# Expert layers of a fused audio block: half-array first-layer products, biases by one-row products, outputs copied by ScalarE, gated sums shared by three engines

### What is the reference?

```python
scores = _layernorm(agg, ln_gamma, ln_beta).reshape(M, HEADS, NUM_EXPERTS).mean(1)
topk_s, topk_i = jax.lax.top_k(scores, TOP_K)
w = jax.nn.softmax(topk_s, axis=-1)
out = jnp.zeros_like(x)
for ei in range(NUM_EXPERTS):
    g = jnp.where(topk_i == ei, w, 0.0).sum(-1)
    hh = jax.nn.gelu(x @ W1[ei] + b1[ei], approximate=False)
    out = out + g[..., None] * (hh @ W2[ei] + b2[ei])
```

### What does the change do?

First-layer products use the 64 features alone, on two halves of the array's rows: the two batches of a pair lie in `pairs` (rows 0 to 63 and 64 to 127), W1 is held twice, and b1 is the Gelu's bias. Round order becomes pair, expert, batch of the pair. The columns are no longer copied to `xT` a second time. The second bias is accumulated in PSUM by a product of one row of ones with one row of b2 before each output product. ScalarE, not VectorE, copies the outputs out of PSUM, two rounds later. In the tail ScalarE scales experts 0 and 1 by the gates tile by tile, GpSimd scales experts 2 and 3 in wide products, and VectorE runs both gating chains one after the other and then adds wide tiles. The spread step moves from round 19 to 21, and the exponentials that ScalarE makes between rounds from 23, 27, 29 to 25, 29, 31.

```diff
-        SPREAD = 19
-        NEAR_EXP, MID_EXP, LATE_EXP = 23, 27, 29
+        SPREAD = 21
+        NEAR_EXP, MID_EXP, LATE_EXP = SPREAD + 4, SPREAD + 8, SPREAD + 10
+        SLOTS_OF_HID = 4
+        UPPER, LOWER = slice(TOP, NT), slice(0, TOP)
+        def round_of(n):
+            return n // (2 * EX), n % (2 * EX) // 2, n % 2
...
 # GpSimd
+            def weigh(e, t):
+                pool.tensor_tensor(yexp[0:P, t, e, :], yexp[0:P, t, e, :], bc(gate[0:P, t, e], 2, [P, t.stop - t.start, D]),
+                                   ALU.mult).then_inc(pool_weighed, 1)
+            pool.wait_ge(gates_ready, 1)
+            weigh(3, UPPER)
+            weigh(2, UPPER)
+            pool.wait_ge(pool_weighed, 2)
+            pool.tensor_tensor(yexp[0:P, UPPER, 3, :], yexp[0:P, UPPER, 3, :], yexp[0:P, UPPER, 2, :], ALU.add).then_inc(pool_weighed, 1)
+            pool.wait_ge(gates_ready, 2)
+            weigh(3, LOWER)
+            weigh(2, LOWER)
...
 # TensorE
-            def hidden(b, e):
-                pe.matmul(ps[:, e, 0:L], w1s[:, e, :], xT[:, b * L:(b + 1) * L], start=True, stop=True).then_inc(hid_full, 1)
-
-            def outputs(b, e):
-                pe.wait_ge(y_copied, b * EX + e + 1)
+            def two_hidden(n):
+                q, e, _ = round_of(n)
+                for w in range(2):
+                    rows = slice(64 * w, 64 * w + 64)
+                    pe.matmul(ps[:, (n + w) % SLOTS_OF_HID, 0:L], w1s[rows, e, :], pairs[rows, q, :],
+                              start=True, stop=True).then_inc(hid_full, 1)
+
+            def outputs(n):
+                _, e, _ = round_of(n)
+                pe.wait_ge(y_copied, n + 1)
                 for k in range(KT):
-                    mm = pe.matmul(ps[0:P, 4 + e % 2, k * D:(k + 1) * D], hid[:, e, k * P:(k + 1) * P], w2s[:, e, :],
-                                   start=True, stop=True)
+                    to = ps[0:P, 4 + n % 2, k * D:(k + 1) * D]
+                    pe.matmul(to, xT[D:D + 1, 0:P], b2_rows[D:D + 1, e, :], start=True, stop=False)
+                    mm = pe.matmul(to, hid[:, n % SLOTS_OF_HID, k * P:(k + 1) * P], w2s[:, e, :], start=False, stop=True)
                 mm.then_inc(y_full, 1)
...
             for n in range(ROUNDS):
                 pe.wait_ge(hid_ready, n + 1)
-                if b + 1 < B:
-                    hidden(b + 1, e)
+                if n % 2 and n + 3 < ROUNDS:
+                    two_hidden(n + 3)
...
 # ScalarE
                 act.activation(pairs[:, q, :], ps[:, q, 0:L], ACT.Copy).then_inc(pairs_ready, 1)
-                cols = xT[0:D, q * 2 * L:(q + 1) * 2 * L].rearrange("d (j w p) -> d j w p", j=KT, w=2)
-                for w in range(2):
-                    act.activation(cols[:, :, w, :], ps[64 * w:64 * w + 64, q, 0:L].rearrange("d (j p) -> d j p", j=KT),
-                                   ACT.Copy).then_inc(xT_ready, 1)
...
+            def expert_output(n):
+                q, e, w = round_of(n)
+                act.wait_ge(y_full, n + SLOTS_OF_HID + 1)
+                act.activation(yexp[0:P, 2 * KT * q:2 * KT * (q + 1), e, :].rearrange("p (j w) d -> p w j d", w=2)[:, w],
+                               ps[0:P, 4 + n % 2, 0:KT * D].rearrange("p (k d) -> p k d", k=KT), ACT.Copy).then_inc(y_copied, 1)
+
             for n in range(ROUNDS):
-                e = n % EX
+                _, e, _ = round_of(n)
                 act.wait_ge(hid_full, n + 1)
                 act.wait_ge(y_full, n + 1)
-                act.activation(hid[:, e, :], ps[:, e, 0:L], ACT.Gelu).then_inc(hid_ready, 1)
+                act.activation(hid[:, n % SLOTS_OF_HID, :], ps[:, n % SLOTS_OF_HID, 0:L], ACT.Gelu,
+                               bias=b1s[:, e:e + 1]).then_inc(hid_ready, 1)
+                if n > 1:
+                    expert_output(n - 2)
...
+            def weigh(t, first, end):
+                n = t.stop - t.start
+                for i in range(first, end):
+                    e, j = i // n, t.start + i % n
+                    act.activation(yexp[0:P, j, e, :], yexp[0:P, j, e, :], ACT.Copy, scale=gate[0:P, j, e:e + 1]).then_inc(act_weighed, 1)
+
+            exponentials(5, wts[0:P, 0:2, UPPER, :], wts[0:P, 0:2, UPPER, :])
+            deviation(0, UPPER)
+            exponentials(6, gate[0:P, UPPER, :], gate[0:P, UPPER, :])
+            act.wait_ge(gates_ready, 1)
+            weigh(UPPER, 0, 3)
+            exponentials(7, wts[0:P, 0:2, LOWER, :], wts[0:P, 0:2, LOWER, :])
+            weigh(UPPER, 3, 16)
+            deviation(1, LOWER)
+            exponentials(8, gate[0:P, LOWER, :], gate[0:P, LOWER, :])
+            weigh(UPPER, 16, 2 * N_UPPER)
+            act.wait_ge(gates_ready, 2)
+            weigh(LOWER, 0, 2 * N_LOWER)
...
 # VectorE
-            def expert_output(n):
-                b, e = divmod(n, EX)
-                v.wait_ge(y_full, n + EX + 1)
-                v.tensor_tensor(yexp[0:P, b * KT:(b + 1) * KT, e, :],
-                                ps[0:P, 4 + e % 2, 0:KT * D].rearrange("p (k d) -> p k d", k=KT),
-                                bc(b2s[0:P, e, :], 1, [P, KT, D]), ALU.add).then_inc(y_copied, 1)
...
             for n in range(ROUNDS):
-                expert_output(n)
                 if n + 1 < HOTS:
                     hot_group(n + 1)
...
+            v.wait_ge(y_copied, ROUNDS + 2)
             for work in (middle, late):
...
-                for e in range(EX):
-                    for j in range(t.start, t.stop):
-                        ins = v.scalar_tensor_tensor(out=h[0:P, j, :], in0=yexp[0:P, j, e, :], scalar=gate[0:P, j, e:e + 1],
-                                                     in1=h[0:P, j, :], op0=ALU.mult, op1=ALU.add)
...
+            def add(e, t):
+                return v.tensor_tensor(h[0:P, t, :], h[0:P, t, :], yexp[0:P, t, e, :], ALU.add)
+
+            finish(0, UPPER)
             v.wait_ge(ends_late, 16 * TOP)
+            finish(1, LOWER)
+            v.wait_ge(act_weighed, N_UPPER)
+            did(add(0, UPPER))
             settle()
-            finish(1, slice(0, TOP))
+            v.wait_ge(act_weighed, 2 * N_UPPER)
+            did(add(1, UPPER))
+            settle()
+            v.wait_ge(pool_weighed, 3)
+            add(3, UPPER).then_inc(out_ready, 1)
+            v.wait_ge(act_weighed, 2 * N_UPPER + N_LOWER)
+            did(add(0, LOWER))
...
+            v.wait_ge(act_weighed, 2 * N_UPPER + 2 * N_LOWER)
+            did(add(1, LOWER))
+            settle()
+            v.wait_ge(pool_weighed, 5)
+            add(2, LOWER).then_inc(out_ready, 1)
```

More of the change, by code:

```diff
@@ L112, in graph_transformer_block @@
                             att_tgt, att_attr, w_qk, w_v, w_o, w_e,
-                            w_gat, att_vec, w1, b2, w2, gat_src, gat_dst,
+                            w_gat, att_vec, w1, b1, b2, w2, gat_src, gat_dst,
                             c_sel, c_ext, c_q_ones, c_eye, c_eyeb, c_iota, c_scale, c_mean, c_centre, c_part, c_lower,
@@ L149, in graph_transformer_block @@
         vecs = sb("vecs", [128, 5, GF])
-        w1s = sb("w1s", [D + 1, EX, HID])
+        w1s = sb("w1s", [128, EX, HID])
+        b1s = sb("b1s", [HID, EX])
         w2s = sb("w2s", [HID, EX, D])
-        b2s = sb("b2s", [128, EX, D])
+        b2_rows = sb("b2_rows", [D + 1, EX, D])
         sel = sb("sel", [128, 2, 3, 4, 128], BF16)
@@ L312, in graph_transformer_block @@
         hid = tok_x[:, 0:EX, :]
-        pairs = view(0, 0, [B // 2, L])
+        pairs = view(3, PACKS * EXTRA * (GF + GH), [B // 2, L])
         yexp = view(0, 0, [NT, EX, D])
@@ L413, in graph_transformer_block @@
         ends_in = sem("ends_in")
+        gates_ready = sem("gates_ready")
+        act_weighed = sem("act_weighed")
+        pool_weighed = sem("pool_weighed")
         out_ready = sem("out_ready")
@@ L471, in graph_transformer_block @@
         ROUNDS = B * EX
-        SPREAD = 19
-        NEAR_EXP, MID_EXP, LATE_EXP = 23, 27, 29
+        SPREAD = 21
+        NEAR_EXP, MID_EXP, LATE_EXP = SPREAD + 4, SPREAD + 8, SPREAD + 10
         FOLD = 27
+        SLOTS_OF_HID = 4
+        UPPER, LOWER = slice(TOP, NT), slice(0, TOP)
+        N_UPPER, N_LOWER = NT - TOP, TOP
         N_CONSTS = 5
@@ L477, in graph_transformer_block @@
         C_BANK, VAR_BANK = (0, 1, 3, 4), (5, 2, 5, 2)
-        N_WEIGHTS = 10
+        N_WEIGHTS = 11
         FIRST = [("qk", 0, 0), ("q0", 0, 0), ("k0", 0, 0), ("score", 0, 0), ("score", 1, 0), ("q1", 0, 0), ("k1", 0, 0),
@@ L561, in _ @@
             for a, b_ in ((wqk[:, :], w_qk), (wv[:, :], w_v), (wo[:, :], w_o), (wgat[:, :], w_gat),
-                          (w1s[:, :, :], w1), (w2s[:, :, :], w2), (b2s[:, :, :], b2.to_broadcast([128, EX, D])),
+                          (w1s[:, :, :], w1), (b1s[:, :], b1), (w2s[:, :, :], w2), (b2_rows[D:D + 1, :, :], b2),
                           (lower[:, :], c_lower),
@@ L603, in _ @@
             if_lists_overflowed(sp, group_in)
-            for half, t in enumerate((slice(TOP, NT), slice(0, TOP))):
```

(69 more changed lines are left out.)

### What does the profiler show before the change?

The page is one execution under the profiler, slowest core; times in us unless marked ns, Lnnn a source line. Parts: engine busy times, 40 slices in busy tenths (PEclk is TensorE's granted clock), DMA queues, the critical chain, the costliest instruction groups (busy, mean ns, idle before and its releaser), DMA issues.

```text
span 487.8 us, 7419 instructions
## 1 busy us (share of the span) xinstructions
PE 349.1 (72%) x2204; PEld 207.1 (42%) x2204; DVE 397.7 (82%) x1292; ACT 226.7 (46%) x516; POOL 225.6 (46%) x222
## 2 busy tenths in 40 slices
PE   4999658777878787877787877399999876920000
PEld 2333325443434343343443337178878655720000
DVE  5997689687987977797789856979997788886985
ACT  3566734555777766768775566111111221322020
POOL 3820500047777777777300000477777774764000
PEclk9999955557998978899997875555555575555555
DMA  7500000000000000000100000111101112110011
GB/s 234 187 1 1 1 1 1 0 1 3 2 2 2 2 1 2 2 1 2 45 2 0 3 1 1 24 8 9 10 8 10 8 9 65 27 37 8 0 35 29
DMA packets 15006, 9.58 MB, mean 20 GB/s; under 512 B 10356, under 2 KB 13895, under 8 KB 14716
## 3 DMA queue, kind: packets, MB, share of 16 engines
q1 hardware_dynamic: 7048, 7.02, 4.6%
q0 software_dynamic: 6832, 1.68, 3.7%
q10 hardware_dynamic: 1092, 0.48, 0.4%
HBM read 6.23 MB, written 2.83 MB: 19 GB/s over the span
## 4 chain that ended last, share of the span: by engine, by line
PE 36%; DVE 23%; POOL 15%; ACT 10%; issue 10%; DMA 2%; ACTq 2%; SPq 0%; DVEq 0%; POOLq 0%
POOL state L657 15%; PE ps L846 8%; DVE negmax L1656 5%; PE ps L723 5%; DVE h L2101 4%; PE ps L826 4%; PE ps L714 3%; PE ps L912 3%; PE ps L918 2%; PE ps L814 2%; ACT big L1086 1%; PE ps L817 1%; ACT sq L1134 1%; DMA state<-node_rows,src_idx 1%; PE ps L937 1%
## 5 line engine op out<-in xcount | busy, mean ns | idle before, releaser
L646 POOL DMA_INDIRECT exchange<-lane_list,slot_i x104 | 103.1, 991 | 76.6 <-DVE slot_i L1355 45.2
L657 POOL DMA_INDIRECT state<-node_rows,src_idx x76 | 72.9, 959 | 94.4 <-DMA node_rows<-tab 71.6
L1656 DVE TENSOR_REDUCE negmax<-ps 125x1 f32<-125x375 f32 x192 | 92.7, 540 | 20.6 <-PE ps L918 18.3
L918 PE MATMUL ps<-big 64*125 64x375 bf16 x168 | 50.4, 389 | 11.6 <-DVE negmax L1656 11.1
L912 PE MATMUL ps<-big 64*125 64x375 bf16 x192 | 55.4, 381 | 2.8 <-ACT big L1140 0.9
L1178 ACT ACTIVATE tok_x<-ps 128x375 f32<-128x375 f32 x32 | 15.3, 484 | 82.7 <-PE ps L991 79.3
L991 PEld LDWEIGHTS ps<-w2s,tok_x 128*125 128x125 f32 x192 | 45.0, 318 | 18.4 <-issue 10.8
L986 PE MATMUL ps<-xT_rows,w1s 65*128 65x375 f32 x64 | 47.1, 846 | 0.0
L846 PE MATMUL ps<-state,big 125*32 125x375 f32 x144 | 41.2, 567 | 5.2 <-ACT big L1086 4.3
L991 PE MATMUL ps<-w2s,tok_x 128*125 128x64 f32 x192 | 42.2, 390 | 2.1 <-ACT tok_x L1178 1.7
L846 PE MATMUL ps<-big 125*32 125x375 f32 x240 | 41.2, 577 | 0.0
(11 more groups left out here) (339 smaller groups left out, 765.8 us busy)
## 6 DMA issues: line engine op xcount, KB each, us to landing
exchange<-lane_list,slot_i POOLq DMA_INDIRECT x104
state<-node_rows,src_idx POOLq DMA_INDIRECT x76, 2.4
big<-in_gat_dst SPq DMA_DIRECT2D x1, 1024.0 KB, 8.0
big<-in_gat_src SPq DMA_DIRECT2D x1, 1024.0 KB, 10.1
big<-maxT SPq DMA_DIRECT2D x64, 1.5 KB
sel<-in_c_sel SPq DMA_DIRECT2D x1, 768.0 KB, 10.9
part_rows<-big SPq DMA_DIRECT2D x1, 703.1 KB
exchange<-own_tab SPq DMA_DIRECT2D x1, 500.0 KB
```

The lines of the kernel that those rows point to most:

```text
L646: pool.indirect_dma_start(out=exchange, out_offset=bass.IndirectOffsetOnAxis(ap=slot_i[:, c:c + 1], axis=0), in_=lane_list[:, c:c + 1], in ...
L657: pool.indirect_dma_start(out=got[:, c, :], out_offset=None, in_=node_rows, in_offset=bass.IndirectOffsetOnAxis(ap=src_idx[:, c:c + 1], ax ...
L918: mm = pe.matmul(ps[0:P, t, 0:L], qst[there:there + 64, 1 - par, pair, t * P:(t + 1) * P], kst[there:there + 64, 1 - par, pair, :], start= ...
L1656: v.tensor_reduce(negmax[0:P, t:t + 1, head], ps[0:P, bank + t, 0:L], AX, ALU.max, negate=True).then_inc(max_done, 1)
```

### How long did it take before?

| what | value |
|---|---|
| time of the profiled execution | 489.6 us |
| its span | 487.8 us |
| granted TensorE clock, whole span | 0.716 |
| granted TensorE clock, 315 to 385 us | 0.50 |
| busy: TensorE / VectorE / ScalarE / GpSimd | 349.1 / 397.7 / 226.7 / 225.6 us |
| output products' weight load, 128 x 125 (L991) | 318 ns mean, x192 |
| bias additions (L1768) | 356 ns mean, x32 |
| six ScalarE activations of 125 x 64 (L1134) | 1.11 us |
| table written, gathers begin (L657) | 310.3 us |
| gathers end | 408.6 us |
| gated sums (L2101), upper half / lower half | 452.5 to 463.1 / 472.9 to 481.9 us |

### What happened to the run time?

New time over old: 1.121, so slower.

The changed kernel takes 547.64 us (median of 4 runs, 544.59 to 549.42) against 486.87 us before on the same chip: ratio 1.121, 95% interval 1.114 to 1.128. It is 61 us slower, and far outside the range of 474 to 502 us. Some executions of the same kernel come out over 1.5% longer than its fastest; every ratio here leaves those out.

A forecast was written before the change was run, and what follows sets the result against it. GpSimd's edge-row gathers and VectorE's serial work set the end, TensorE the rounds; afterwards rounds would gate the late sums. 487.7 plus 18 lost minus 13.5 from the tail gave about 491, forecast as 490 us, range 474 to 502.

The forecast's parts named there:

- its likeliest case: Whole kernel: slower by over 1%, chance 0.42, against 0.25 for within 1% and 0.33 for faster by over 1%.
- the price of a bias pass: Second layer on TensorE: six added one-row passes at 0.19 us each, bound by weight load, add about 1.15 us per round.
- the rounds lose 18 us: Expert rounds: 10 us over 22 rounds of about 3.85 us, plus up to 8 from later spread and exponentials.
- The first layer: First-layer products on TensorE: opposite 64-row halves overlap, so about 0.7 us per round instead of 1.36.
- the later spread and exponentials: Between rounds: spread two rounds later and exponentials behind ScalarE's copies add up to 8 us.
- The tail: Gated sums at the end: 19.6 us on VectorE shrink to about 6 us behind the second gating chain, returning 13.5 us.
- The strongest way to the other side: One-row loads overlap earlier products, rounds near 3 us, gathers still gate, tail gains: 474 us; faster by over 1% had 0.33.

### Why was the prediction wrong?

The prediction was 490 us with 474 to 502; the kernel took 547.6 us. It had the direction (slower was its likeliest case) and the right place, and it mis-sized one term by a wide margin.

**The main cause.** The bias of the second layer, put in as a product over one row before each output product over 128 rows, makes TensorE change the height of its products (the number of rows they use) six times per round. Each change costs about 0.19 us at the 1.2 GHz level, and it falls on the 128-row product as much as on the one-row product: both went from 0.42 to 0.61 us. The round adds up from measured parts: six old passes 1.26, six new passes 1.26, six changes of height at 0.19 1.14, histogram 0.85, first layer 0.78, together 5.29 us, as the trace shows. Thirty-two such rounds end at 494 us instead of 431 and take the place of the gathers as what gates the late sums. Runs show the parts. With the bias products made over 128 rows, in the same number and order, a product took 0.42 us again and the kernel 499.7 us in one run and 507.9 in another: 40 to 48 us of the loss went with the changes of height. An estimated 33 of them are shorter products at the same clock (32 rounds of 1.05 us); the rest is not split up, and in the faster run a stretch of 30 us at a granted clock of 0.99 is in it. With the bias products left out the kernel took 484.7 us, so the six passes themselves cost some 15 to 23 us more. What is left of the change is as fast as the kernel before (ratio 0.997, interval 0.992 to 1.001).

The Trainium skill's page "TensorEngine Tiling (Array Packing)" (section Key Properties) says that changing the tiling mode, and not just the tile, drains TensorE. It does not say that a product over one row is another mode; if it is, the runs agree, with 0.17 to 0.19 us for each change between products of one row and of 128. That the engine drains there is not visible in a trace.

**The step that failed: the price of a bias pass.** The prediction took 0.19 us per added pass, from the old output passes, and left those at their old price: 1.15 us per round, 3.85 us in all. Its argument that one row would load as slowly as 128 was right (301 ns against 306 ns mean). What it did not ask was what stands next to the pass. In the old stream the output products followed each other; in the new one no product of the second layer follows one of its own height. The term was 1.15 us and measured 2.4 us (3.66 less 1.26). The prediction let the rounds lose 18 us and they lost 63: 45 of the 58 us by which it fell short, and 32 rounds of 1.25 us are about 40 of these. Another 8 us are what the tail did not return. Of the last 4 us 2 lie in its own sum, since 487.7 + 18 - 13.5 make 492.2 and not 490; the others were not taken apart.

**The first layer: right, and worth almost nothing.** Products on opposite row halves were to take 0.7 us per round and took 0.78. But with the bias products left out, when TensorE needed 3 us for a round, the gating chains began at 440.3 us instead of 442.0. The gathers were not in the way: they had left the chain that ended last. From 322 to 360 us that chain was VectorE's own work of 3.29 us per round, and behind it the order of the work, with the spread two rounds later and the first exponentials between rounds at 402.4 us instead of 394.0. In this the prediction, which had rounds and not gathers gate the late sums and priced the later spread and exponentials at up to 8 us, was right in kind; VectorE's share of a round it did not weigh. Which of the two took more of the saving was not tried.

**The tail: right way, under half the size.** It was to return 13.5 us. From the first operation of the gating chains to the last addition it took 34.8 us instead of 39.9, 5.1 us less, and the new tail alone in the kernel before gave a ratio of 0.993, a difference that its interval (0.985 to 1.001) does not set apart from nothing. Three things took the rest in the changed kernel. GpSimd's wide products stretched three of VectorE's small operations in the lower gating chain to 1.5 or 1.6 us, about 4 us in all; held back until the lower gates were known, they left those operations at 0.2 us. The additions end 8.9 us behind the last gates, not 6: the prediction counted 22 ScalarE products and two wide additions, but by program order VectorE has seven additions left there, the upper half's too, and makes them without a wait; two of them, beside GpSimd's products, took 2.09 us where one as wide, begun before GpSimd's, took 1.02. ScalarE was done earlier, at 535.1 us, though its tiles took 0.24 us each instead of 0.19; that price was misread, since the six instructions in 1.11 us were three activations and three reads of an accumulator. And VectorE stood idle for 1.9 us in the upper gating chain, for which the trace names no cause. The Trainium skill's page "SBUF — State Buffer" (section Who interferes with whom) says that a VectorE instruction with two inputs in SBUF contends with a GpSimd instruction that reads SBUF; the stretched operations have two such inputs, and the run in which GpSimd's products came later agrees.

**The strongest way to the other side** was 474 us, from one-row loads that overlap the products before them. Even with no bias products at all the kernel took 484.7 us, so 474 was out of reach: it rested on the same 13.5 us of the tail, and on gathers that stay the gate.

### What carries over to other kernels?

Before adding a small product to a TensorE stream, read not only its own pass but the pass of its neighbours: a thin product between tall ones charges both, and here the same bias over 128 rows, which does 128 times the arithmetic, ran 40 to 48 us faster. Give a bias to an engine that touches the data anyway, or make its product as tall as its neighbours and keep products of one height together. And ask of every saving what gates next; behind half-price first-layer products stood VectorE's 3.29 us per round. Behind a serial chain, count what program order leaves to do, and not only what was made last: seven additions stood there, not two.

### What did the runs show of the hardware that was not expected?

- A change between one-row and 128-row products costs 0.17 to 0.19 us on TensorE at a granted clock of 0.50, in either direction. At 1.00 the alternating products of the changed kernel took 0.36 us (442.0 to 443.3 us) where tall ones of the kernel with 128-row bias products took 0.22, so a change costs about 0.14 us there. The one row lay at row 64 of the array; whether its height or its place counts was not separated.
- In the kernel without bias products, the step from the 128-row histogram to the 64-row first layer shows 0.15 us of the same kind (1.00 us against 0.85 up to 128-row products). The 65-row first layer of the kernel before shows none: the histogram takes 0.85 us up to it too (370.21 to 371.06 us). So not every difference in rows is charged.
- Without such changes an f32 pass of 125 weight columns and 64 moving columns takes 0.21 us at a granted clock of 0.50 whether it has one row or 128. For one row this is worked out from six passes in 1.44 us less one change.
- Three VectorE operations of 0.2 us took 1.5 to 1.6 us each while GpSimd multiplied wide tiles, and two wide additions took 2.09 us where one as wide, begun before GpSimd's products, took 1.02.
- With tall bias products the granted clock rose to 0.99 between 385 and 415 us in a stream that had run at 0.50 until then. What raised it was not tried.
